# Mamba block: the order of convolutions, gate in-products, SiLU and output projection within a pipelined period

**Profile.** How to read it: one execution, slowest core, us unless ns; L and a number is a source line. 1 busy time by engine, 2 the same in 40 slices (tenths; PEclk the granted TensorE clock), 3 DMA queues, 4 the chain that set the end, 5 groups by cost and what they waited for, 6 DMA issues and landing times. The chain is left out here.

```text
span 2973.3 us, 33061 instructions
## 1 busy us (share of the span) xinstructions
PE 2536.4 (85%) x11182; PEld 1676.4 (56%) x11182; DVE 2150.7 (72%) x1840; ACT 1508.2 (51%) x2475; POOL 1335.5 (45%) x792
## 2 busy tenths in 40 slices
PE   5889898999989676579999947898989747999998
PEld 2334343434444232379999933454444336999997
DVE  1189999999999999534444417887979756777775
ACT  2565757666673633155665522322222014888886
POOL 0055666656665656356666410000000006778775
PEclk7999999999999988689999978998999866999999
DMA  4156565655556555354454240010101005888885
GB/s 138 44 143 169 144 169 129 163 149 149 155 136 152 132 155 142 66 153 101 108 116 100 43 117 0 15 43 14 43 0 43 0 29 168 249 257 256 255 250 152
DMA packets 233731, 360.04 MB, mean 121 GB/s; under 512 B 26194, under 2 KB 141650, under 8 KB 233634
## 3 DMA queue, kind: packets, MB, share of 16 engines
q1 hardware_dynamic: 195074, 299.73, 36.3%
q0 software_dynamic: 38400, 59.09, 9.2%
q10 hardware_dynamic: 160, 0.07, 0.0%
HBM read 320.16 MB, written 47.05 MB: 124 GB/s over the span
## 5 line engine op out<-in xcount | busy, mean ns | idle before, releaser
L576 POOL TENSOR_TENSOR mam_w<-mam_w,mam_bc 128x1024 f32<-128x1024 f32 x256 | 601.5, 2350 | 556.0 <-DVE mam_wp L509 556.0
L605 PE MATMUL mam_yacc<-mam_w,keep_ident 128*128 128x512 f32 x1024 | 515.3, 629 | 114.3 <-POOL mam_w L576 113.3
L515 DVE TENSOR_TENSOR_SCAN mam_w<-mam_dA,mam_wp 128x1024 f32<-128x1024 f32 x256 | 585.5, 2287 | 36.8 <-ACT mam_dA L386 6.7
L1882 PE MATMUL mix_bank<-mix_prod,keep_ident 128*128 128x512 f32 x864 | 404.5, 626 | 70.8 <-DVE mix_prod L1750 31.3
L605 PEld LDWEIGHTS mam_yacc<-mam_w,keep_ident 128*128 128x128 f32 x1024 | 190.7, 196 | 391.5 <-POOL mam_w L576 206.9
L386 ACT ACTIVATE mam_dA<-mam_delta,mam_a_neg 128x511 f32<-128x511 f32 x512 | 332.9, 711 | 127.3 <-DVE mam_w L515 126.9
L762 POOL TENSOR_SCALAR rt_tile_id<-keep_iota,rt_tile 128x72 fp32r<-128x72 f32 (+1 forms) x64 | 41.5, 663 | 753.3 <-DVE rt_tile L875 753.3
L509 DVE TENSOR_TENSOR mam_wp<-mam_du,mam_bc 128x1024 f32<-128x1024 f32 x256 | 344.6, 1346 | 31.6 <-DMA mam_bc<-s_bc 6.4
L1882 PEld LDWEIGHTS mix_bank<-mix_prod,keep_ident 128*128 128x128 f32 x864 | 171.5, 201 | 290.0 <-issue 216.9
L647 PE MATMUL mam_fb<-mam_xs,mam_w_conv 128*128 128x512 f32 x512 | 239.6, 594 | 3.5 <-ACT mam_raw L392 3.5
L1125 PE MATMUL ex_hp<-ex_xTs,ex_w1s 128*128 128x256 f32 x1872 | 232.4, 284 | 6.8 <-issue 4.9
(11 more groups left out here) (251 smaller groups left out, 3817.5 us busy)
## 6 DMA issues: line engine op xcount, KB each, us to landing
mam_bc<-s_bc SPq DMA_DIRECT2D x256, 512.0 KB, 4.9
ex_w<-in_w SPq DMA_DIRECT2D x94, 1024.0 KB, 5.7
s_h<-s_modrow SPq DMA_DIRECT2D x16, 512.0 KB, 11.3
ex_b<-in_b SPq DMA_DIRECT2D x47, 128.0 KB, 3.8
mam_x<-in_x SPq DMA_DIRECT2D x8, 512.0 KB
mam_xres<-in_x SPq DMA_DIRECT2D x8, 512.0 KB, 7.6
mam_rep<-s_modrow SPq DMA_DIRECT2D x8, 512.0 KB, 8.4
s_x<-mam_x SPq DMA_DIRECT2D x8, 512.0 KB, 5.9
```

The lines of the kernel that those rows point to most:

```text
L515: nc.vector.tensor_tensor_scan(w[q % 4][:, :, :].rearrange("p m t -> p (m t)"), dA[q % 4][:, :, :].rearrange("p m t -> p (m t)"), wp[:, :, ...
L576: nc.gpsimd.tensor_tensor(w[q % 4][:, :, :], w[q % 4][:, :, :], cn, ALU.mult).then_inc(hc_ok.sem, 1)
L605: ins = nc.tensor.matmul(yacc[:, m, :], ident[:, :], w[q % 4][:, m, :], start=False, stop=(q % NS == NS - 1))
L1882: mm = nc.tensor.matmul(bank[:, b0 + i, :], ident[:, :], prod[n % 4][:, 512 * i:512 * (i + 1)], start=a, stop=z)
```

**Old kernel.**

| what | value |
|---|---|
| median of 3 runs | 2974.09 us (2971.82 to 2974.28) |
| the profiled execution | 2975.12 us, span 2973.3 us |
| PE (TensorE matmul) busy | 2536.4 us, 85% |
| DVE (VectorE) busy | 2150.7 us, 72% |
| ACT (ScalarE) busy | 1508.2 us, 51% |
| POOL (GpSimd) busy | 1335.5 us, 45% |
| 360 to 590 us (scans running) | of 230 us: PE 216.6, DVE 218.8, ACT 143.3, POOL 140.1; granted clock 0.99 |

**Reference program.**

```python
xz = x @ W_in
xs, res = jnp.split(xz, 2, axis=-1)
xc = conv(xs, conv_k) + conv_b          # 4 taps, two groups of 256 channels
u = silu(xc)
dbc = u @ W_x                            # dt_raw, B, C
delta = clip(softplus(dt_raw @ W_dt + b_dt), 0.001, 0.1)
dA = exp(delta[..., None] * -exp(A_log))
h_t = dA_t * h_(t-1) + delta_t * u_t * B_t
y_t = sum_n h_t * C_t  + u * D
out = (y * silu(res)) @ W_out
```

**Patch.** The four convolutions follow each other without in-products between them (places 20 to 35); the in-products 4 to 7, which make the gate half (res), come behind them at 38 to 41 instead of at 22, 26, 31 and 35. A convolution's bank is emptied 6 places after its start instead of 8. SiLU is split: the half for u at place 41, which waits for the convolutions and the old projection, and the half for the gate at 48, which waits for the in-products; before, both were at 45. The four output projections move from 100, 102, 104 and 105 to 100 to 103.

```diff
         front_mm = [(10, "turn", 0), (10, "turn", 1), (12, "in", 0), (14, "in", 1), (17, "in", 2), (19, "in", 3),
-                    (20, "conv", 0), (22, "in", 4), (25, "conv", 1), (26, "in", 5), (30, "conv", 2), (31, "in", 6),
-                    (34, "conv", 3), (35, "in", 7), (44, "xb", 0),
+                    (20, "conv", 0), (24, "conv", 1), (28, "conv", 2), (32, "conv", 3),
+                    (38, "in", 4), (39, "in", 5), (40, "in", 6), (41, "in", 7), (44, "xb", 0),
                     (48, "dt", 0), (48, "dt", 1), (50, "dt", 2), (50, "dt", 3)]
...
-            def silu(b, par):
+            def silu_u(b, par):
                 if before(b, 2):
                     act.wait_ge(t_mm.sem, t_mm.at(b - 2, 2))
                 act.wait_ge(ev["conv"].sem, ev["conv"].at(b))
+                nc.scalar.activation(su[par][:, MD:, :], raw[:, MD:, :], ACT.Silu).then_inc(silued.sem, 1)
+
+            def silu_z(b, par):
                 act.wait_ge(ev["in"].sem, ev["in"].at(b))
-                for g in (1, 0):
-                    nc.scalar.activation(su[par][:, MD * g:MD * g + MD, :], raw[:, MD * g:MD * g + MD, :], ACT.Silu).then_inc(silued.sem, 1)
+                nc.scalar.activation(su[par][:, 0:MD, :], raw[:, 0:MD, :], ACT.Silu).then_inc(silued.sem, 1)
...
-                    + [(place + 8, conv_out(i)) for place, kind, i in front_mm if kind == "conv"]
-                    + [(45, silu), (50, dbc_rows), (52, dt_out(0)), (54, dt_out(1)), (56, softplus), (112, rstd_x1), (117, scaled_x1), (125, turned2)], unit)
+                    + [(place + 6, conv_out(i)) for place, kind, i in front_mm if kind == "conv"]
+                    + [(41, silu_u), (48, silu_z), (50, dbc_rows), (52, dt_out(0)), (54, dt_out(1)), (56, softplus), (112, rstd_x1), (117, scaled_x1), (125, turned2)], unit)
...
-                    at = [place + s for s in ((0, 1, 2, 3) if i < MD - 1 else (0, 1, 3, 5))]
+                    at = [place + s for s in range(TAPS)]
...
-            periods(pe, events + [(100, out(0)), (102, out(1)), (104, out(2)), (105, out(3)), (120, turn2), (123, logits)], unit)
+            periods(pe, events + [(100, out(0)), (101, out(1)), (102, out(2)), (103, out(3)), (120, turn2), (123, logits)], unit)
```

**Forecast.** VectorE's back-to-back products and scans were taken to bound the kernel while a scan runs, with ScalarE's dA needed in time. Late dA +41 us and an earlier start of some 4 us gave +37 us: 3011 us, range 2990 to 3024.

**Effect.** Slower: a run takes 1.5% more time than it did.

The changed kernel takes 3017.41 us (median; 3010.24 to 3020.32) against 2973.88 us: ratio 1.0147, 95% interval 1.0132 to 1.0162, slower by 43.5 us. The trace is of the execution of 3010.24 us (span 3008.4), the shortest of the four; it accounts for 35.1 us of span against the profiled execution of before.

| | before | after | difference |
|---|---|---|---|
| start of the first scan | 143.25 | 136.38 | -6.9 |
| first to last scan (starts) | 1044.1 | 1087.7 | +43.6 |
| start of the last scan to the end | 1785.9 | 1784.3 | -1.6 |
| span | 2973.3 | 3008.4 | +35.1 |

What follows compares the result with a forecast made beforehand.

Steps and rivals of the forecast that it cites:

- The main cause: ScalarE before unit 9's scan: SiLU's wait for the old output projection makes dA late, about 6.8 us in six periods, +41 us.
- a chain: TensorE after the gate frees yacc: 17 gapless slots of 1.72 us, so the last output projection ends at 572.3 us.
- the estimate: Before unit 9's scan: projection end, SiLU, table load and dA give 577.0 against 570.2 us wanted, about 6.8 us lost per period.
- The earlier start: At the block's start: uninterrupted convolutions and less work before the first dA let the first scan begin some 4 us earlier.
- the loss comes back at no later place: Rest of the kernel: no later place found where the roughly 6.8 us lost in each of six periods is recovered.
- the strongest alternative: ScalarE at SiLU's u half: projection already ended, no dA late, only the earlier start left, about 2969 us; no separate chance given.

**Why the prediction was right.**

The prediction was +37 us, 3011 us; measured were +43.5 us at the median, and +35.1 and +39.0 us in the two executions that were traced.

**The main cause is the one forecast: a wait in ScalarE's list that now stands in front of a dA with no slack left.** ScalarE executes its list in order. SiLU of the u half must not overwrite su until the output projection of the batch two earlier has read it. The change moved that SiLU from in front of the dA of scan unit 13 to in front of that of unit 9, which VectorE wants 17.3 us earlier (in the period read before, the scans of units 9 and 13 began at 570.18 and 587.48), while the projection ended only 5.3 us earlier after the start of the gate (30.75 instead of 36.0). VectorE then stood still for 6.5 to 7.1 us before the scan of unit 9, in six periods, 41.0 us in all. Three variants show it: with SiLU two places later the kernel took 2964.9 us and no dA behind it was late, with one place later 2991.6 us in the one execution made, with 18.5 us of such waits, and with SiLU at its new place but the dependence taken away (the gate's product written over the other half of su) 2967.0 us, where the change as it stands took 3017.4 us. In the last of these, TensorE's order and the extra table loads remain, so neither of them is the price. The Trainium skill (PSUM — Partial Sum Buffer, section Engine vs sequencer instructions) says that ScalarE's queue is strictly first in, first out; the trace agrees: ScalarE stood 11.55 us before SiLU, with the table already loaded, and dA of unit 9 came only behind it.

**The size of the loss was right because it was counted on TensorE, not on ScalarE.** The end of the projection was forecast as a chain: the gate frees yacc, and 17 slots of 1.72 us follow without a gap. From the start of the gate to the end of the projection the chain gave 30.7 us; 30.75 were measured. With SiLU (1.91 measured), the table load (1.28) and the two halves of dA (1.33) behind it the estimate was 6.8 us a period (its terms as written add up to 6.7), the measured mean 6.8 (41.0 / 6).

**The earlier start was put at 4 us; the trace shows 6.9.** The first scan began at 136.4 us instead of 143.25. Of this 0.7 us is not the change's: the block's first product on TensorE began that much earlier. From that product to the first scan it took 93.7 us before, and 87.5 and 87.6 us in the two executions of the changed kernel, so 6.1 to 6.2 us less where 4 were forecast; the term was too small. It also varies: with SiLU one place later the same stretch took 90.9 us, only 2.8 less. There TensorE took 6.65 us for in-products 6 and 7, against 5.37 and 3.67 us in the two executions of the changed kernel; the granted clock over them was 0.69 where they took 5.37 and 1.00 where they took 3.67.

**The forecast that the loss comes back at no later place held, but a further cost was missed.** While ScalarE stood before SiLU it could not empty the bank of in-product 4, so in-product 6 on TensorE waited 6.6 us and then ran at the lower clock (3.78 us instead of 1.88); TensorE fell behind, and later gates waited for yacc: 6.4 us more, at six gates. Without the dependence, or with SiLU two places later, only 0.4 us of this is left. It is a second effect of the same wait, and it goes with the lower clock behind it: with SiLU one place later in-product 6 waited 3.4 to 3.5 us in each of six periods; in the two where it then took 1.98 us the next gate was not late, and in three of the four where it took 3.0 to 3.8 us that gate waited 1.2 to 1.6 us. Waits for B and C by DMA fell by 3.5 us, and the part behind the last scan was 1.6 us shorter. The sum of the trace: 41.0 + 6.4 - 3.5 - 6.9 - 1.6 = 35.4, against 35.1 in the span. That the whole came out so near to +37 is partly luck: what the forecast left out or put too small, +6.4, -3.5, -1.6 and -2.9, nearly cancels.

The outcome forecast as the strongest alternative, no stall and about 2969 us, is close to what the order of the change brings without the wait: 2965 and 2967 us. Its condition, that the projection ends before ScalarE arrives at SiLU, was not met: in the period read ScalarE was free at 566.4 us and the projection ended at 577.9. What stays open is that the longer executions of the changed kernel took 6 to 10 us more than the two traced; a later first scan, as with SiLU one place later (4 us), is one candidate, not shown.

**What to carry to other kernels.**

On an in-order engine, what an instruction waits for is paid by everything behind it in the list: when an operation is moved forward, look for the first consumer behind it that has a deadline, and compare that deadline with the end of the slowest thing the operation waits for, worked out on the engine that produces it. Two cheap repairs follow from the same view, and both turned a loss of 1.5% into a gain of 0.1 to 0.2% here: move the wait behind the work with the deadline, or let the two sides use different storage.

**What the runs showed of the hardware.**

A table load does not wait for what the activation behind it waits for: in the changed kernel SiLU's table was loaded at 565.14 us, directly behind the last dA, and SiLU began at 577.97, when the projection had ended. With the dependence taken away, from dA to SiLU to dA, a switch of tables cost the 1.28 us of the load and gaps of about 0.02 us (553.15, 554.44, 556.37, 557.67). The Trainium skill (ScalarE: Activation LUTs, section What ACT_TABLE_LOAD costs) gives 1283 ns for the load, as here, and 1380 ns of drain besides; no such drain shows between these instructions.

TensorE after its wait of 6.6 us, in two stretches of the changed kernel (the columns: stretch and its length; busy us and instructions of PE, PEld, DVE, ACT, POOL; granted clock; share of DMA; GB/s):

```profile
560.00:578.00 18.00, 18.00 (x59) 11.02 (x58) 14.86 (x10) 5.66 (x9) 11.70 (x5) 1.00 0.60 143
586.20:592.50 6.30, 6.25 (x8) 2.72 (x9) 6.11 (x4) 4.74 (x8) 4.48 (x2) 0.55 0.29 71
```

Before the wait the granted clock was 1.00 (2.4 GHz); behind it the mean was 0.55, so nearly all of these 6.3 us went by at 1.2 GHz, and the four instructions of in-product 6 took 3.78 us instead of 1.88. By this the wait cost some 3 us more than itself (an estimate: 0.45 of 6.3 us). Not every wait does: with SiLU one place later TensorE waited 3.41 us before the same product, and at 445 us it then took 1.98 us (granted clock 1.00 from 445 to 450 us), at 714 us 3.78 (0.50 from 714.5 to 719.5).
